# Two more blocks of exponentials added up on GpSimd, one row-sum matmul group fewer and one a head later on TensorE

## The diff under test

POOL adds five blocks a head onto those of j = 0 instead of three: (1,1), (1,2), (1,3), (2,2) and (2,3). The first add of a head now also waits until DVE has made the negative row maxima of the head behind it. `sums` runs for j = 3 and j = 0 alone; j = 3 moves with the values of j = 3 from u = 6 to u = 7, and j = 0 from u = 8 to u = 4 of the next head step. The gate matmul and the steps of the gate and the mixing behind it move by one to four units; the mean of the mixed rows stands one unit behind the last `weigh` instead of two.

```diff
--- before.py
+++ after.py
@@ -19,8 +19,8 @@
 CAUSAL = -1e30
 UNITS = 11
 UNITS2 = 10
-ADDS = T - 1
-SUMS = T - 1
+ADDS = 5
+SUMS = 2
 LAG = 6
 HEADS = B * NH
 KROWS = 3 * D
@@ -895,15 +895,20 @@
 
                 pool.wait_ge(S["p2_exp"], h.g * UNITS2 + v + 1)
                 pool.wait_ge(S["values"], h.g * T + 1)
-                to = prob_0[:, h.n % 2, unit_pass2(v)[1]]
+                j, i = unit_pass2(v)
+                if j > 1:
+                    pool.wait_ge(S["added"], h.g * ADDS + [unit_pass2(w) for w in range(T, UNITS2)].index((j - 1, i)) + 1)
+                to = prob_0[:, h.n % 2, i]
                 nc.gpsimd.tensor_tensor(to, to, prob_j[:, v - T], ALU.add).then_inc(S["added"], 1)
 
             def body(bt):
                 t1, t2 = bt.shift(-1), bt.shift(-2)
                 for n in range(NH):
-                    ending = Head(bt, n - 2)
+                    begun, ending = Head(bt, n - 1), Head(bt, n - 2)
                     for u in range(UNITS):
                         if ending.real() and u < ADDS:
+                            if u == 0 and begun.real():
+                                pool.wait_ge(S["minus_max"], begun.g + 1)
                             add(ending, T + u)
                         if n == 0 and t2.real():
                             if u == 3:
@@ -924,8 +929,8 @@
                             pool.wait_ge(S["fgw"], t2.num + 1)
                             pool.wait_ge(S["fo"], t2.num + 1)
                             nc.gpsimd.tensor_tensor(res[:], fo[:], bcast(fgw[:], 2, D), ALU.mult).then_inc(S["scaled"], 1)
-                        if n == 3 and t1.real() and u in (2, 4, 6, 8):
-                            mix(t1, u // 2 - 1)
+                        if n == 3 and t1.real() and u in (4, 6, 8, 10):
+                            mix(t1, u // 2 - 2)
 
             run_batches(body, FIRST, LAST)
 
@@ -1064,7 +1069,7 @@
                 if u == 4 and ahead.real():
                     dve.wait_ge(S["q1"], ahead.g + 1)
                     nc.vector.tensor_tensor(q2[:], b_prep[:], q1[:].bitcast(F32), ALU.subtract).then_inc(S["q2"], 1)
-                if u == (7, 8, 9, 8)[n] and ending.real():
+                if u == (8, 8, 9, 8)[n] and ending.real():
                     dve.wait_ge(S["values"], (ending.g + 1) * T)
                     dve.wait_ge(live_in, (ending.bt.num + 1) * 16 * NE)
                     nc.vector.tensor_tensor(OT[:, ending.bt.par, ending.n], b_out[:], live[:, ending.n],
@@ -1106,18 +1111,18 @@
                     if u == 6:
                         gate_2(t2)
                 if n == 2 and t1.real():
-                    if u == 7:
+                    if u == 9:
                         weights_1(t1)
-                    if u == 8:
+                    if u == 10:
                         weights_2(t1)
+                if n == 3 and t1.real():
+                    if u == 1:
+                        weights_3(t1)
+                    if u == 2:
+                        weights_4(t1)
+                    if u in (3, 5, 7, 9):
+                        weigh(t1, u // 2 - 1)
                     if u == 10:
-                        weights_3(t1)
-                if n == 3 and t1.real():
-                    if u == 0:
-                        weights_4(t1)
-                    if u in (1, 3, 5, 7):
-                        weigh(t1, u // 2)
-                    if u == 9:
                         mean(mixed_h, sum_a, S["mixed"], (t1.num + 1) * T, S["ln_a"], t1)
                 if n == 3 and u == 6 and t2.real():
                     dve.wait_ge(S["scaled"], t2.num + 1)
@@ -1158,10 +1163,11 @@
                     wait(act, S["values"], (nx.num - 1) * NH * T)
                     nc.scalar.activation(V[:, nx.par].rearrange("p t f -> p (t f)"), b_prep[:], ACT.Copy).then_inc(S["V"], 1)
                 if n == 2 and t1.real():
-                    if u == 1:
+                    if u == 5:
                         act.wait_ge(S["gate_mm"], t1.num + 1)
                         nc.scalar.activation(SG[:], b_sum[:], ACT.Copy).then_inc(S["SG"], 1)
-                    if u == 9:
+                if n == 3 and t1.real():
+                    if u == 0:
                         act.wait_ge(S["w_chain"], (t1.num + 1) * 5)
                         nc.scalar.activation(gexp[:], logit[:], ACT.Exp).then_inc(S["gexp"], 1)
                 if n == 0 and t2.real():
@@ -1280,6 +1286,7 @@
 
             def between(bt, n, u):
                 _, begun, ending, nxt, ahead = heads(bt, n)
+                late = Head(bt, n - 3)
                 t1, t2, nx = bt.shift(-1), bt.shift(-2), bt.shift(1)
                 if u == 1 and begun.real():
 
@@ -1314,21 +1321,20 @@
                     if u == 4:
                         values(ending, 1)
                         values(ending, 2)
-                    if u == 6:
-                        values(ending, 3)
-                        sums(ending, 3)
-                        sums(ending, 2)
-                    if u == 8:
-                        sums(ending, 0)
-                if u == 10 and begun.real():
-                    values(begun, 0)
-                if n == 2 and u == 0 and t1.real():
+                if u == 4 and late.real():
+                    sums(late, 0)
+                if n == 2 and u == 4 and t1.real():
 
                     pe.wait_ge(S["OT"], (t1.num + 1) * NH)
                     for h in range(NH):
                         ins = nc.tensor.matmul(b_sum[D * h:D * h + D, :], k["gate"][:, h], OT[:, t1.par, h],
                                                start=False, stop=True, skip_group_check=True)
                     ins.then_inc(S["gate_mm"], 1)
+                if u == 7 and ending.real():
+                    values(ending, 3)
+                    sums(ending, 3)
+                if u == 10 and begun.real():
+                    values(begun, 0)
                 if n == 0 and t2.real():
                     if u == 7:
                         pe.wait_ge(S["fx"], t2.num + 1)
@@ -1352,7 +1358,7 @@
                             ins = nc.tensor.matmul(b_tail[:, NH * i:NH * i + NH], foT[:, P * i:P * i + P], k["fgate"][:],
                                                    start=True, stop=True, skip_group_check=True)
                         ins.then_inc(S["fg"], 1)
-                if n == 2 and t1.real() and u == 6:
+                if n == 2 and t1.real() and u == 8:
                     pe.wait_ge(S["SG"], t1.num + 1)
                     wait(pe, S["lg2"], t1.num)
                     turn(b_tail, lambda i: SG[:, P * i:P * i + P]).then_inc(S["sgT"], 1)
@@ -1364,10 +1370,8 @@
                         ins = nc.tensor.transpose(b_tail[:, P * h:P * h + P], OT[:, t1.par, h, P * i:P * i + P], ident[:])
                     ins.then_inc(S["on"], 1)
 
-                if n == 2 and t1.real() and u == 10:
-                    natural(0)
-                if n == 3 and t1.real() and u in (2, 4, 6):
-                    natural(u // 2)
+                if n == 3 and t1.real() and u in (1, 4, 6, 8):
+                    natural(u // 2 - (u > 1))
 
 
             def body(bt):
```

## What the kernel has to compute

```python
scores = einsum('bnesd,bntd->bnest', q, k) * d ** 0.5 + causal
att = softmax(scores, axis=-1)
qkv = einsum('bnest,bntd->bnesd', att, v)
out = transpose(where(pad, 0.0, qkv)).reshape(b, nh, s, ne * d)
gs = softmax(einsum('bnsf,nef->bnse', out, gate_w) + gate_b, axis=-1)
mixed = einsum('bnsed,bnse->bnsd', out.reshape(b, nh, s, ne, d), gs)
hn = layernorm(mixed + resid, ln_g, ln_b)     # then fc1, fc2, a layernorm, a gate
```

## Baseline

| | us |
|---|---|
| time, median of 3 (lowest, highest) | 1260.26 (1255.68, 1261.3) |
| the profiled execution's own time | 1259.14 |
| its span | 1257.4 |
| PE busy | 1107.9 (88%) |
| DVE busy | 974.0 (77%) |
| POOL busy | 691.9 (55%) |
| ACT busy | 643.3 (51%) |
| chain that ended last, by engine | PE 53%, DVE 23%, DMA 10%, POOL 5%, issue 5%, ACT 2% |

### Profiler output for the unedited kernel

One profiled execution on the slowest core, in us unless ns is written; L12 is line 12 of the kernel. 1 busy time (PEld: TensorE's weight loads), 2 busy tenths in 40 slices (PEclk: granted clock), 3 DMA queues, 4 the chain that ended last, 5 costly groups with the idle time before them and its releaser, 6 DMA issues.

```text
span 1257.4 us, 22193 instructions
## 1 busy us (share of the span) xinstructions
PE 1107.9 (88%) x7590; PEld 607.5 (48%) x7590; DVE 974.0 (77%) x2573; ACT 643.3 (51%) x1249; POOL 691.9 (55%) x615
## 2 busy tenths in 40 slices
PE   5787886789999999999999999999999999999842
PEld 3554554344555545454555454545455545555421
DVE  5997995556878787878787878888888878787542
ACT  4777885245455554545544545454545454545410
POOL 4676775023555565656555564656565655555653
PEclk8998998689999999999999999999999999999965
DMA  6323341657373746364646565655546374643000
GB/s 192 126 85 116 95 109 21 97 78 103 55 105 61 97 61 94 61 94 60 95 72 89 75 91 76 94 73 82 84 72 94 61 108 62 95 65 48 11 9 8
DMA packets 74528, 99.74 MB, mean 79 GB/s; under 512 B 8240, under 2 KB 35280, under 8 KB 74416
## 3 DMA queue, kind: packets, MB, share of 16 engines
q1 hardware_dynamic: 74416, 98.32, 47.8%
HBM read 21.36 MB, written 4.19 MB: 20 GB/s over the span
## 4 chain that ended last, share of the span: by engine, by line
PE 53%; DVE 23%; DMA 10%; POOL 5%; issue 5%; ACT 2%; SPq 1%; POOLq 0%; DVEq 0%; ACTq 0%
PE b_p L1226 10%; PE b_out L1263 9%; PE b_p L1243 7%; PE b_sum L1276 6%; DVE b_p L945 6%; DMA QS_low<-mrow 5%; DMA QS_high<-q 4%; PE b_tail L1364 3%; PE b_p L1246 3%; PE b_hp L613 2%; PE b_tail L1214 2%; PE b_p L1231 2%; DVE e L368 2%; DVE fx L1027 2%; DVE s_row_max L950 2%
## 5 line engine op out<-in xcount | busy, mean ns | idle before, releaser
L945 DVE CUSTOM_DVE_ANT_0 b_p<-b_p,causal 128x512 f32<-128x512 f32 (+1 forms) x512 | 316.7, 634 | 122.1 <-PE b_p L1226 121.9
L899 POOL TENSOR_TENSOR s_prob<-s_prob,s_prob_j 128x512 f32<-128x512 f32 x192 | 254.5, 1348 | 211.1 <-PE b_out L1263 205.9
L1204 ACT ACTIVATE s_prob_j<-b_p 128x512 f32<-128x512 f32 x384 | 219.8, 595 | 164.7 <-PE b_p L1243 110.5
L1204 ACT ACTIVATE s_prob<-b_p 128x512 f32<-128x512 f32 x256 | 152.5, 597 | 242.7 <-PE b_p L1243 144.2
L1226 PE MATMUL b_p<-KS,QS_low 96*128 96x256 f32 (+3 forms) x512 | 175.7, 401 | 21.8 <-DVE s_row_max L945 17.6
L1226 PE MATMUL b_p<-KS,QS_high 96*128 96x256 f32 (+3 forms) x512 | 157.4, 364 | 0.8
L950 DVE TENSOR_REDUCE s_row_max<-b_p 128x2 f32<-128x512 f32 (+1 forms) x192 | 132.0, 687 | 33.6 <-PE b_p L1231 32.7
L1226 PEld LDWEIGHTS b_p<-KS,QS_low 96*128 96x128 f32 x512 | 89.9, 196 | 134.3 <-DVE s_row_max L945 52.2
L1243 PE MATMUL b_p<-QS_low,KS 98*128 98x512 f32 x320 | 141.0, 441 | 10.5 <-DMA QS_low<-mrow 10.5
L1243 PE MATMUL b_p<-QS_high,KS 98*128 98x512 f32 x320 | 142.2, 446 | 1.9 <-ACT s_prob_j L1204 1.4
L1226 PEld LDWEIGHTS b_p<-KS,QS_high 96*128 96x128 f32 x512 | 88.3, 190 | 81.1 <-DVE s_row_max L950 26.8
(11 more groups left out here) (170 smaller groups left out, 2082.9 us busy)
## 6 DMA issues: line engine op xcount, KB each, us to landing
QS_low<-q SPq DMA_DIRECT2D x96, 256.0 KB, 5.6
QS_high<-q SPq DMA_DIRECT2D x96, 256.0 KB, 6.7
adj<-in_adj SPq DMA_DIRECT2D x16, 1024.0 KB, 5.4
KS<-s SPq DMA_DIRECT2D x48, 256.0 KB, 5.6
live<-live SPq DMA_DIRECT2D x64, 128.0 KB, 8.6
x_all<-in_x SPq DMA_DIRECT2D x16, 256.0 KB, 5.7
out<-fo SPq DMA_DIRECT2D x16, 256.0 KB, 5.2
QS_low<-mrow SPq DMA_DIRECT2D x32, 16.0 KB
```

The costliest lines, as they stand in the source:

```text
L899: nc.gpsimd.tensor_tensor(to, to, prob_j[:, v - T], ALU.add).then_inc(S["added"], 1)
L945: nc.vector.tensor_tensor_reduce(out=src, in0=src, in1=k["causal"][:, N - width:N], scale=1.0, scalar=-3e38, op0=ALU.add, op1=ALU.max, acc ...
L1204: nc.scalar.activation(prob(h, v).rearrange("p e q -> p (e q)"), b_p2[:, v % 2], ACT.Exp, scale=SCALE).then_inc(S["p2_exp"], 1)
```

## A guess before measuring

The prediction took PE to bound the second phase, busy for 851.86 of 900 us at a granted clock of 1.00. Its terms, -29 - 13 + 16 + 8 + 6 = -12 us, gave 1247 us, between 1226 and 1270.

## Timing with the edit

The edit cost 3.8% of the run time.

| | before | after |
|---|---|---|
| time, median (lowest, highest), us | 1259.7 (1255.68, 1261.3) | 1309.2 (1306.34, 1312.2) |
| ratio to before, 95% interval | | 1.0379 [1.0353, 1.0406] |
| span of the profiled execution, us | 1257.4 | 1309.8 |
| PE, DVE, POOL busy, us | 1107.9, 974.0, 691.9 | 1110.9, 994.2, 848.1 |
| granted clock, mean over the span | 0.954 | 0.921 |

What follows compares the result with a forecast made beforehand.

Steps and rivals of the forecast that it cites:

- PE saves 29 us: Second phase, PE: dropping the sums of j = 2 saves 0.45 us a head, times 64 heads, 29 us.
- the wait behind the negative maxima gains 13 us: DVE's negative maxima, once a batch: 0.18 us instead of 1.23 with POOL's add behind; 0.8 us for 16 batches.
- POOL's longer list gives back 16 us at the residual add: Second head step, u = 3: four POOL adds ahead delay the residual add past PE's transposes, 1 us a batch.
- the mean costs 8 us: Fourth head step: five adds delay the mixing, so the mean of the mixed rows waits for POOL, 0.5 us a batch.
- 6 us for the sums of j = 0 stacked with two value groups in one unit: Some 2.3 us of PE without scores while DVE needs most of its time; 0.1 us lost a head.
- The way to the other side: POOL's load delays DVE and PE over 1 us in two or three head steps a batch: 1272 us; slower, chance 0.24.

## Looking back

### Why the prediction was wrong

**The main cause of the measured outcome.** The change made PE stand still at two places of every batch, for 1.3 and 1.4 us on average, where it waited about 0.1 us before: ahead of its transposes of fx and of fo, the scaled inputs of two layer norms. Behind these waits the granted clock often fell from 1.00 to 0.50 for 3.4 us, in 8 and in 4 of 14 batches. With POOL's reciprocal roots put ahead of its fourth add, and its last two adds behind fx, the kernel took 1280.63 us instead of 1309.2; with the late sums of j = 0 and the gate matmul put ahead of the transposes of fo it took 1279.91; with both, 1254.3, against some 1260 to 1262 before. Mending the two places takes back the whole loss of 49.5 us and a little more.

**Step "PE saves 29 us": the amount was taken off PE, and most of it was not gained.** The prediction counted 0.45 us a head for the sums of j = 2, 1.8 us a batch. They are gone from the trace: in batches without a fall of the clock PE is busy for 57.15 us before and for 54.95 with both places mended. But work taken from PE is a gain only where PE is what ends last. In the third head step it was not: fo is ready 3.8 us after the negative maxima in both kernels, whatever PE does, and moving 1.06 us of gate matmul from in front of it only made PE wait. The prediction had no term for that move. Even with both places mended a batch takes 59.9 us instead of 60.3 (the prediction read 59). What stands there instead are longer waits of PE for the negative maxima, of which the prediction counted only the 0.5 us a batch of the mean: 23.5 us in 28 times from 300 to 1150 us, against 5.3 us in 13 times before. At the end of the third head step DVE now makes steps of the gate's softmax, which the change moved to the last two units, right ahead of the maxima, and PE waits 0.8 us; at the end of the fourth it waits 0.86 us. That these waits and the falls behind them take up the rest is not shown by a run that mends them.

**Step "the wait behind the negative maxima gains 13 us": right in its mechanism, wrong in its size.** The instruction fell from 1.23 to 0.18 us, as foreseen. With this line alone the kernel took 1257.75 us, a ratio of 0.9976 [0.9949, 1.0003], about 3 us and not clear of noise. The second head step kept 0.55 of its 1.05 us, and in half of the batches of the profiled execution the clock fell in the first step, which then took some 17.0 instead of 15.5 us. That DVE is held up by POOL at all is what the Trainium skill's page "SBUF — State Buffer" says under "SBUF: two separate sides": a DVE operation with two SBUF inputs and a POOL operation lock a pair of ports against each other, and the one that comes second waits. The traces agree: 0.18 to 1.23 us for the maxima, 0.69 to 1.75 for fx, beside POOL adds of some 1.27 us.

**Step "POOL's longer list gives back 16 us at the residual add": wrong place.** That add ended just in time; PE's matmuls waited for it 0.3 us in all and its weight load 0.4 us a batch. The prediction followed POOL's fourth add in the second head step and not in the first, where POOL's longest instruction, the roots of 2.92 us, stands behind the same adds and feeds PE through DVE. In the batches where PE waited longest, fx ended 1.25 us later after the negative maxima, and PE reached it some 0.7 us earlier: 2.0 us of wait. Of the 1.25 us, 0.2 is fx's later start and 1.06 its own length beside the fifth add.

**Step "the mean costs 8 us": near for its own head step, without what follows.** DVE waits 1.31 us a batch for POOL's last mix there, and the fourth head step grew by 0.6 us, 10 us in all. Not counted were PE's wait of 0.86 us for the negative maxima behind it and the clock's falls behind that wait, in 6 of 14 batches of the kernel after. Moving the mean behind the negative maxima did not give it back: on top of both mends, with which the kernel took 1254.3 us, it gave 1265.05. The fourth step fell to 13.2 us and the first rose from 14.7 to 17.25, as POOL's adds then started beside DVE's centring of the mixed rows, which took 1.70 us instead of 0.69, and PE waited 1.26 us behind it.

**Step "6 us for the sums of j = 0 stacked with two value groups in one unit": not measured by itself.** Stacking was the rival explanation of the loss, and unstacking was not needed to get it back: three of the four head steps keep it in the mended kernel, and the third even has the sums and the gate matmul, some 1.04 us each, stacked at u = 0.

**What no step of the prediction held: the clock.** It took the granted clock of 1.00 as given. Keeping PE busy during both waits with matmuls of no use, the chains as late as ever, gave 1292.73 us, 16.5 of the 49.5 us back, and raised the clock of the second phase from 0.96 to 0.99. The waits' own length, 1.3 + 1.4 us in 16 batches, is 43 us; less what remains of the wait for fx with both edits (0.4 us a batch, 6 us) and with the 16.5 us that is 54 us, near the 54.9 us that the two edits gave. The split is worked out, the total is measured. The Trainium skill's page "TensorE: Matmul & The Clock Gate" says under "What's actually happening" that "the default state is throttled, and activity releases the throttle"; the traces agree in that each of the 19 falls of the kernel after from 300 to 1200 us begins behind a wait of PE, though behind many waits of the same length there is none.

The way to the other side that the prediction named, POOL holding up DVE and PE by over 1 us in two or three head steps, is the nearest to what happened: the first and the third head step grew by 1.2 and 1.6 us. It was given a chance of 0.24, and its price of 1272 us does not follow from its own condition: two or three steps of over 1 us a batch beyond what PE saves are 32 to 48 us or more in 16 batches, 1292 to 1308 us. It named neither the two chains nor the clock.

### What to carry to other kernels

When work is taken from the engine that seems to bound a pipeline, list the results of other engines that it waits for in each stage, and how far ahead of it each one is ready; where the margin is smaller than the work taken away, the engine will stand still instead of finishing earlier. Work moved onto a spare engine should be put behind that engine's links in such chains, not ahead of them, and not where it starts beside an operation of DVE on two SBUF tensors. On PE price a new wait of about 1 us or more in a busy loop with a possible fall of the clock behind it as well (1.6 us a time here, behind some of the waits and not behind others), or fill it with other work.

### What the runs showed of the hardware

- PE's granted clock fell to 0.50 behind 8 of 14 waits for fx (2.0 us), 4 of 14 waits for fo (1.4 us) and 6 of 14 waits of 0.86 us for the negative maxima, all between 300 and 1200 us of the kernel after. With the kernel before and POOL's first add of a head put behind the negative maxima, it fell behind a wait of about 1.05 us in the same unit of the same head step in 7 of 14 batches and not in the others.
- Matmuls of no use in a wait can pay: with 3.0 us of them a batch the kernel was 16.5 us faster than without.
- A POOL add that starts just ahead of a DVE operation with two SBUF inputs lengthened it by some 1.05 us: 0.69 to 1.75 us for 128x512, 0.18 to 1.23 us for 128x16. The adds themselves stayed at some 1.3 us.
